# The last phase's first two groups: steps written out in the order of the first group's chain

## The chip, the cores and the metric

One NeuronCore of a Trainium2 chip runs the whole program. Time is the device time of one execution in microseconds (us). The engines are TensorE (PE, its weight loads PEld), VectorE (DVE), ScalarE (ACT), GpSimd (POOL) and SyncE (SP), each of which executes its own list in order; they meet at semaphores.

## The reference

Two layers, each a cross-attention-like mixer and a feed-forward part, on x of 64 x 64 x 256 (4096 rows of 256). The last phase computes the second layer:

```
x = x + tanh(g_xattn[1]) * L1_xattn(layernorm(x), ctx_2048)
x = x + tanh(g_ffn[1])   * L1_ffn(layernorm(x))

# L1_xattn, per row, with h_pooled from the context alone
gate_x = sigmoid(block_diag(x, w_input) + b);  gate_a = sigmoid(block_diag(x, w_a) + b)
log_a  = -8 * softplus(a_param) * gate_a;      a = exp(log_a)
y = a * h_pooled + x * gate_x * sqrt(1 - exp(2 * log_a))

# L1_ffn
hidden = silu(x @ W1.T) * (x @ W3.T);  out = fwht(hidden) / sqrt(1024) @ W2.T
```

The Hadamard transform is applied to W2 instead of to hidden; one half of it is done in the phase before (`half_rotated` in HBM), the other half (a 128 x 128 Hadamard matrix times four pieces of 512 columns) in this phase.

## The kernel before

Three phases follow each other: attention, the experts, and the function `gate_and_ffn`, which is the one that changes. In it the 4096 rows are 8 groups of 512 rows (GT = 4 tiles of 128). For each group the expert results are gathered from HBM by row index (two gathers a tile, `gather` on GpSimd) and added to x (`combine` on VectorE); then come the statistics (`stats_of`, VectorE), the reciprocal root (`rstd_of`, GpSimd), the shift (`shift_of`, VectorE), the normalized rows xn (`norm_of`, ScalarE), their transposition (`turn`, TensorE) and its split into high and low parts (`take_gate`, `low_gate`), the gate matmuls (`gates`), the two tanh (`tanhs`), the decay a (`decays`), clip and square (`square`, GpSimd), the root (`root`, ScalarE), the scaling of a with the pooled context (`scale`, GpSimd), y (`make_y`, VectorE), the turn back (`turn_back`, TensorE), `update` of x (VectorE), the second norm with the same functions under the key "ffn", and eight chunks of feed-forward products (`products`, `down`, and on the other engines `chunk`, `high`, `product`, `low`).

Every engine has a list of its own, written as loops over steps `st` from -2 to 7 and chunks m from 0 to 7: in step st the products of group st stand between the rest of the chain of group st + 1 and the beginning of group st + 2. The steps -2 and -1 have no products; they fill the pipeline with groups 0 and 1 in the order of a full step. Placed among them are the sums of the context for the pooled vector (`add_up`, TensorE, in eight parts of 512 KB: parts 0 to 4 ahead of everything, parts 5 to 7 behind the gates of group 0), the reduction of them (`select_pooled`, VectorE), and the second half of W2's rotation, in four pieces: `rotate` (TensorE) into one PSUM buffer, `take_rotated` (ScalarE), `rotated_low` (VectorE); a piece needs the one before to be taken. SyncE's list loads a_param, four small tensors, the eight parts of the context and last the half-rotated W2 (1 MB). GpSimd's list has the gathers of groups 0 and 1 ahead of all its steps.

Buffers tie the lists together too: t_ps holds what turn and turn_back write, xn is shared by both norms and all groups, and y_ps holds the context sums and the rotation before it takes the products of `down`.

Of the kernel before, what the change touches and what calls it, by code (L numbers as in the profile page):

```python
# [13 lines left out]
ALU = mybir.AluOpType  # L14
# [3 lines left out]
BATCH, CH, D = 64, 64, 256  # L18
TILES = BATCH * CH // P
# [1526 lines left out]
def gate_and_ffn(nc, dram, x, ident, tanh_gain, ys, result_at, shares, attn, half_rotated, w13, out):  # L1546
# [12 lines left out]
    with ExitStack() as ctx:  # L1559
# [89 lines left out]
        def is_group(j):  # L1649
            return 0 <= j < GROUPS  # L1650
# [3 lines left out]
        @block.sync  # L1654
        def _(sp):
            sp.dma_start(a_param[:], dram["a_param"]).then_inc(param_in, 16)
            for dst, src in ((gate_w[:], dram["gate_blocks"]), (bias[:], dram["gate_bias"]),
                             (hadamard[:], dram["hadamard"]), (head_mask[:], dram["head_mask"])):
                sp.dma_start(dst, src).then_inc(small_in, 16)
            rows = dram["ctx_2048"][0:BATCH, :, :].rearrange("(n b) c t -> (b c) n t", b=2)  # L1660
            per = TILES // PARTS
            for r in range(PARTS):
                sp.dma_start(context[:, per * r:per * r + per, :], rows[:, per * r:per * r + per, :])\
                    .then_inc(context_in[r], 16)
            sp.dma_start(w2_half[:], half_rotated).then_inc(w2_in, 16)
            rows = out.rearrange("(n b) c t -> (b c) n t", b=2)
            for g in range(GROUPS):
                sp.wait_ge(s["added"], g + 1)
                sp.dma_start(rows[:, GT * g:GT * g + GT, :], x[:, GT * g:GT * g + GT, :]).then_inc(out_stored, 16)
            sp.wait_ge(out_stored, 16 * GROUPS)  # L1670

        @block.gpsimd
        def _(pool):
            def gather(j):

                if j >= 2:
                    pool.wait_ge(s["combined"], 2 * GT * (j - 1))
                for q in range(2 * GT):
                    at, r = GT * j + q % GT, 2 * GT * (j % 2) + q
                    pool.indirect_dma_start(  # L1680
                        out=gathered[r][:], out_offset=None, in_=ys[:, :],
                        in_offset=bass.IndirectOffsetOnAxis(ap=result_at[:, q // GT, at:at + 1], axis=0))\
                        .then_inc(gather_in[r], 16)
# [27 lines left out]
                                                   .to_broadcast([P, per, CH]), ALU.mult)  # L1711
                last.then_inc(s["scaled"], 1)

            gather(0)
            nc.gpsimd.memset(half[:], -0.5).then_inc(s["half_set"], 1)
            nc.gpsimd.memset(ones[:], 1.0).then_inc(s["ones_set"], 1)
            pool.wait_ge(s["half_set"], 1)
            gather(1)
            for st in STEPS:
                if is_group(st + 1):  # L1720
                    square(st + 1)
                if is_group(st + 2):
                    rstd_of("gate", st + 2)
                if is_group(st + 1):
                    scale(st + 1)
                if is_group(st + 3) and st + 3 >= 2:
                    gather(st + 3)
                if is_group(st + 1):
                    rstd_of("ffn", st + 1)

        @block.scalar
        def _(act):
# [76 lines left out]
            act.wait_ge(s["bias_ready"], 1)  # L1809
            act.wait_ge(s["decay_ready"], 1)  # L1810
            act.wait_ge(s["ones_set"], 1)
            for st in STEPS:
                for m in range(CHUNKS):
                    if is_group(st):
                        chunk(st, m)
                        if m > 0:
                            high(st, m - 1)
                    if m == 0 and is_group(st + 1):
                        decays(st + 1)
                    if st == -1 and m in (1, 3):  # L1820
                        take_rotated(m // 2)
                    if m == 2 and is_group(st + 1):
                        root(st + 1)
                    if m == 3 and is_group(st + 2):
                        norm_of("gate", st + 2)
                    if m == 4 and is_group(st + 2):
                        take_gate(st + 2)
                    if st == -1 and m in (5, 6):
                        take_rotated(m - 3)
                    if m == 6 and is_group(st + 1):  # L1830
                        norm_of("ffn", st + 1)
                    if m == 7 and is_group(st + 1):
                        take_ffn(st + 1)
                if is_group(st):
                    high(st, CHUNKS - 1)
                if is_group(st + 2):
                    tanhs(st + 2)

        @block.vector
        def _(dve):  # L1840
            def combine(j, w):

                for t in range(GT):
                    n, r = GT * j + t, 2 * GT * (j % 2) + GT * w + t
                    dve.wait_ge(gather_in[r], 16 * (j // 2 + 1))
                    if w == 1:
                        dve.wait_ge(s["combined"], 2 * GT * j + t + 1)
                    nc.vector.scalar_tensor_tensor(out=x[:, n, :], in0=gathered[r][:], scalar=shares[:, w, n:n + 1],  # L1848
                                                   in1=x[:, n, :], op0=ALU.mult, op1=ALU.add).then_inc(s["combined"], 1)

            def stats_of(k, j):
                if k == "gate":
                    dve.wait_ge(s["combined"], 2 * GT * (j + 1))
                else:
                    dve.wait_ge(s["updated"], j + 1)
                for t in range(GT):
                    last = nc.vector.bn_stats(stats[k][:, t, :], x[:, GT * j + t, :])  # L1857
                last.then_inc(norm[k]["stats_raw"], 1)
                dve.wait_ge(norm[k]["stats_raw"], j + 1)
                wait_count(dve, norm[k]["eps_added"], j)  # L1860
                wait_alone(dve)
                for t in range(GT):
                    last = nc.vector.bn_aggr(mean_var[k][:, t, :], stats[k][:, t, :])
                last.then_inc(norm[k]["stats_done"], 1)
# [120 lines left out]
                nc.vector.tensor_reduce(pooled[:].rearrange("p h b -> p (h b)"), selected, AX_X, ALU.add)\  # L1985
                    .then_inc(s["pooled_ready"], 1)

            for st in STEPS:
                for m in range(CHUNKS):
                    if is_group(st):  # L1990
                        product(st, m)
                        if m > 0:
                            low(st, m - 1)
                    if m == 0 and is_group(st + 2):
                        combine(st + 2, 0)
                    if m == 1 and is_group(st - 1):
# [3 lines left out]
                    if m == 2 and is_group(st + 2):  # L2000
                        stats_of("gate", st + 2)
                    if m == 2 and is_group(st + 1):
                        if st + 1 == 0:
                            select_pooled()
                        use_gate(st + 1)
                    if st == -1 and m in (2, 3):
                        rotated_low(m - 2)
                    if st == -1 and m in (5, 6):
                        rotated_low(m - 3)
                    if m == 3 and is_group(st + 2):  # L2010
                        shift_of("gate", st + 2)
                    if m == 3 and is_group(st + 1):
# [7 lines left out]
                        shift_of("ffn", st + 1)  # L2020
                    if m == 7 and is_group(st + 1):
                        low_ffn(st + 1)
                if is_group(st):
                    low(st, CHUNKS - 1)
            add(GROUPS - 1)

        @block.tensor
        def _(pe):
            def turn(k, j):

                pe.wait_ge(norm[k]["xn_ready"], j + 1)
                if k == "gate":
                    wait_count(pe, s["lo_taken"], 2 * (j - 1))
                else:
                    pe.wait_ge(s["updated"], j + 1)
                for kc in range(2):
                    for t in range(GT):
                        last = nc.tensor.transpose(t_ps[:, kc, t * P:(t + 1) * P], xn[:, t, kc * P:(kc + 1) * P], ident[:])  # L2038
                    last.then_inc(s["turned_" + k], 1)

            def turn_back(j):

                pe.wait_ge(s["y_ready"], j + 1)
                if is_group(j + 1):
                    pe.wait_ge(s["gate_all_taken"], 2 * j + 4)
                else:
                    pe.wait_ge(s["lo_taken"], 2 * j)
# [63 lines left out]
                if parts[-1] == PARTS - 1:  # L2111
                    last.then_inc(s["pool_made"], 1)

            add_up(range(0, 5))
            pe.wait_ge(small_in, 64)
            pe.wait_ge(s["gate_split"], 1)
            for st in STEPS:
                if st == 0:
                    pe.wait_ge(s["rotated_low"], 4)
                if is_group(st):  # L2120
                    pe.wait_ge(s["lo_taken"], 2 * st + 2)
                for m in range(CHUNKS):
                    if is_group(st):
                        products(st, m)
                    if st == -1 and m in (1, 3):
                        rotate(m // 2)
                    if m == 4 and is_group(st + 2):
                        turn("gate", st + 2)
                    if m == 5 and is_group(st + 1):
                        turn_back(st + 1)  # L2130
                    if st == -1 and m in (5, 6):
                        rotate(m - 3)
                    if m == 7 and is_group(st + 1):
                        turn("ffn", st + 1)
                    if m >= 2 and is_group(st):
                        if st == 0 and m == 2:
                            pe.wait_ge(s["pooled_ready"], 1)
                        down(st, m - 2)
                    if m < 2 and is_group(st - 1):
                        down(st - 1, CHUNKS - 2 + m)  # L2140
                if is_group(st + 2):
                    gates(st + 2)
                if st == -2:
                    add_up(range(5, PARTS))
            for m in (CHUNKS - 2, CHUNKS - 1):
                down(GROUPS - 1, m)

# [107 lines left out]
```

## Time and profile before

| | us |
|---|---|
| median of three runs | 1501.66 (1500.9 to 1511.5) |
| profiled execution | 1497.75 |
| its span on the core | 1496.1 |
| TensorE busy | 1355.9 (91%) |
| VectorE, ScalarE, GpSimd busy | 918.5, 757.1, 615.2 |
| first instruction of the last phase's start shown below | 1099.71 |
| first feed-forward product of the last phase | 1172.11 |

All trace times are us from the start of the span. The granted clock is a share of TensorE's full 2.4 GHz; 0.50 is 1.2 GHz. An idle time is shown only where the profile has one, with what ended it.

### The profile page before, as it was taken

To read this page: it belongs to the slowest core of one execution; us is meant where nothing else is said; L and a number is where in the kernel's file an instruction comes from. 1 tells how busy PE (TensorE), PEld (TensorE's weight loads), DVE (VectorE), ACT (ScalarE), POOL (GpSimd) and SP (SyncE) were. 2 spreads that over 40 slices of the span, in tenths; PEclk is the share of its full clock that TensorE was granted. 3 is DMA by queue.
4 is the path that set the end of the run, shared out by engine and by line. 5 is a ranking of instruction groups with operands and counts; after the bars stand their busy time and mean duration, and the time that the engine had idled before them with its cause. 6 is when DMAs were issued, how large, how long until landed. Compare 5 with 4: busy or idle time off the path is not lost. (4 is left out here: it accounts for less than half of the span.)

```text
span 1496.1 us, 30809 instructions
## 1 busy us (share of the span) xinstructions
PE 1355.9 (91%) x9954; PEld 997.3 (67%) x9955; DVE 918.5 (61%) x1683; ACT 757.1 (51%) x1205; POOL 615.2 (41%) x722
## 2 busy tenths in 40 slices
PE   4899999999999849999898999999967799999998
PEld 2444444444444428888787888888865688888887
DVE  6788888888888348776554333333334566666653
ACT  0466777777777634432242333333314666666652
POOL 5455555555555016643465433200044344554220
PEclk9999999999999759999999999999965899999999
DMA  6122212121212023111554333211161011111000
GB/s 190 59 69 65 70 61 71 61 71 61 73 63 68 3 72 103 58 57 64 185 179 166 95 91 95 66 53 53 50 193 52 4 40 43 43 29 43 15 15 29
DMA packets 88015, 107.60 MB, mean 72 GB/s; under 512 B 10816, under 2 KB 78784, under 8 KB 87296
## 3 DMA queue, kind: packets, MB, share of 16 engines
q1 hardware_dynamic: 78192, 74.57, 15.7%
q0 software_dynamic: 9744, 31.99, 6.8%
q8 instruction: 47, 0.77, 0.2%
q14 instruction: 32, 0.26, 0.1%
HBM read 54.10 MB, written 25.03 MB: 53 GB/s over the span
## 5 line engine op out<-in xcount | busy, mean ns | idle before, releaser
L361 DVE TENSOR_REDUCE row_max<-s_ps 128x4 f32<-128x1024 f32 x256 | 312.6, 1222 | 61.0 <-PE s_ps L499 59.4
L417 ACT ACTIVATE e_t<-st_ps 128x1024 f32<-128x1024 f32 x256 | 262.1, 1024 | 143.2 <-PE st_ps L499 138.6
L515 PE MATMUL o_ps<-e_t,v_st 128*32 128x256 f32 x2048 | 169.4, 403 | 0.0
L499 PE MATMUL st_ps<-q_st,k_st 32*128 32x256 f32 x1024 | 132.3, 334 | 39.4 <-ACT e_t L417 15.2
L499 PEld LDWEIGHTS st_ps<-q_st,k_st 32*128 32x128 f32 x1024 | 81.0, 190 | 119.2 <-issue 76.4
L499 PE MATMUL s_ps<-k_st,q_st 32*128 32x256 f32 x1024 | 132.3, 340 | 7.9 <-DMA q_st<-q_part 6.7
L1680 POOL DMA_INDIRECT gathered_tail<-sorted_results,result_at x64 | 70.3, 1099 | 154.3 <-POOLq L2171 136.0
L1538 PE MATMUL y_ps_moe<-w_all_moe,xt_hi_moe 128*128 x568 | 113.5, 283 | 5.0 <-DVE xt_lo_moe L1356 5.0
L1362 DVE TENSOR_TENSOR h_all_moe<-silu_moe,u_ps_moe 128x512 f32<-128x512 f32 x71 | 48.8, 687 | 109.7 <-PE u_ps_moe L1516 109.7
L1917 DVE TENSOR_TENSOR h_all_tail<-silu_tail,u_ps_tail 128x512 f32<-128x512 f32 x64 | 43.9, 685 | 115.3 <-ACT silu_tail L1788 68.7
L1040 ACT COPY y_sb_moe<-y_ps_moe 128x256 f32<-128x256 f32 x71 | 26.4, 372 | 164.5 <-PE y_ps_moe L1538 164.5
L1516 PE MATMUL g_ps_moe<-w_all_moe,xt_hi_moe 128*128 x284 | 107.5, 420 | 0.0
L1516 PE MATMUL u_ps_moe<-w_all_moe,xt_hi_moe 128*128 x284 | 101.3, 397 | 0.0
L1538 PEld LDWEIGHTS y_ps_moe<-w_all_moe,xt_hi_moe 128*128 128x128 f32 x568 | 92.8, 190 | 8.7 <-issue 5.9
L499 PEld LDWEIGHTS s_ps<-k_st,q_st 32*128 32x128 f32 x1024 | 78.8, 192 | 13.3 <-DMA q_st<-q_part 7.1
L1352 DVE TENSOR_TENSOR xt_lo_moe<-t_ps_moe,xt_hi_moe 128x256 fp32r<-128x256 f32 x71 | 30.1, 424 | 92.3 <-ACT xt_hi_moe L1027 92.3
L878 POOL DMA_INDIRECT sorted_rows<-xn_moe,slots_moe x64 | 64.0, 1000 | 52.6 <-DVE slots_moe L1151 35.3
L1538 PE MATMUL y_ps_moe<-w_all_moe,xt_lo_moe 128*128 x284 | 80.2, 282 | 0.0
L1788 ACT ACTIVATE silu_tail<-g_ps_tail 128x512 f32<-128x512 f32 x64 | 38.0, 594 | 82.6 <-PE g_ps_tail L2076 82.4
L2088 PE MATMUL y_ps_tail<-w_hi_tail,h_hi_tail 128*128 128x256 f32 x256 | 73.6, 287 | 0.5 <-DVE h_lo_tail L1924 0.5
L1035 ACT ACTIVATE silu_moe<-g_ps_moe 128x512 f32<-128x512 f32 x71 | 42.5, 598 | 59.1 <-PE g_ps_moe L1516 59.1
L2088 PE MATMUL y_ps_tail<-w_hi_tail,h_lo_tail 128*128 128x256 f32 x256 | 71.6, 280 | 0.0
(323 smaller groups left out, 3507.1 us busy)
## 6 DMA issues: line engine op xcount, KB each, us to landing
k_st<-k_part SPq DMA_DIRECT2D x96, 128.0 KB, 2.1
q_st<-q_part SPq DMA_DIRECT2D x96, 128.0 KB
stage_moe<-in_experts POOLq DMA_DIRECT2D x21, 512.0 KB, 4.3
rows_in_moe<-sorted_rows SPq DMA_DIRECT2D x71, 128.0 KB, 2.1
sorted_results<-y_sb_moe SPq DMA_DIRECT2D x71, 128.0 KB, 1.7
c_in<-in_ctx SPq DMA_DIRECT2D x32, 128.0 KB, 2.2
xn_moe<-in_ctx SPq DMA_DIRECT2D x8, 512.0 KB
context_tail<-in_ctx SPq DMA_DIRECT2D x8, 512.0 KB, 9.1
```

Of the source, the lines that this page charges most:

```text
L361: nc.vector.tensor_reduce(out, s_ps[p % 2][:], AX_X, ALU.max).then_inc(s["max_taken"], 1)
L417: nc.scalar.activation(e_t[t % 4][:], st_ps[:], ACT.Exp, scale=float(DH) ** -0.5)\
L499: last = nc.tensor.matmul(out, w, moving, start=True, stop=True)
L515: last = nc.tensor.matmul(o_ps[32 * j:32 * j + 32, u % 2, :], v_st[r][:, half_, u * UH + j, :], e_t[(2 * u + j // 2) % 4][:, j % 2, half_, :],
L878: pool.indirect_dma_start(out=xs[:, :], out_offset=bass.IndirectOffsetOnAxis(ap=slots[:, w, GT * j + t:GT * j + t + 1], axis=0), in_=xn[j ...
L1035: nc.scalar.activation(silu[c % 2][:], g_ps[c % 2][:], ACT.Silu).then_inc(r2["silu_done"], 1)
L1362: nc.vector.tensor_tensor(h_all[c % 2][:], silu[c % 2][:], u_ps[c % 2][:], ALU.mult)\
L1516: last = nc.tensor.matmul(bank[c % 2][:], t[b][:, kc * P:(kc + 1) * P], w_flat[:, bass.ds(where + ((w * 3 + kc) * PIECE + base), FF)], sta ...
L1538: last = nc.tensor.matmul(y_ps[:, 2 * ((c - 1) % 2), :], h[:, m * P:(m + 1) * P], w_flat[:, bass.ds(where + ((w * 3 + 2) * PIECE + m * D), ...
L1680: pool.indirect_dma_start(out=gathered[r][:], out_offset=None, in_=ys[:, :], in_offset=bass.IndirectOffsetOnAxis(ap=result_at[:, q // GT, ...
L1917: nc.vector.tensor_tensor(h_all[m % 2][:], silu[m % 2][:], u_ps[n % 2][:], ALU.mult)\
L2088: last = nc.tensor.matmul(y_ps[:, t, :], h[:, m, t * P:(t + 1) * P], w[:, m * D:(m + 1) * D], start=(m == 0 and b == 0 and t % 2 == 0), st ...
```

## The change

The steps -2 and -1 go out of the loops (which now run over the groups 0 to 7) and are written out on each engine:

- SyncE: the first context part goes ahead of the four small tensors, W2 behind them, then the other seven parts.
- GpSimd: group 0's gathers are ordered by tile; group 1's are cut in three and five with the reciprocal root of group 0's first norm between them; group 2's in four and four with that of its second norm between; clip and square of group 0 are not there any more.
- TensorE: context part 0, then the four rotations with parts 1 to 3 between them, group 0's turn and gates, parts 4 to 7, the turn back of group 0, both turns, group 1's gates. The turn back of group 0 waits for group 0's copies alone; the turn of group 1 waits for the update of group 0, and the turn of group 0's second norm for group 1's copies.
- ScalarE: the four rotated pieces are taken first, then groups 0 and 1 in the order below.
- VectorE: the four low parts of the rotation first, then `combine_first` (additions and statistics tile by tile), and clip and square of group 0 in `square_first`.

```
 SyncE
+            load_context((0,))
             for dst, src in ((gate_w[:], ...
                 sp.dma_start(dst, src).then_inc(small_in, 16)
             sp.dma_start(w2_half[:], half_rotated).then_inc(w2_in, 16)
+            load_context(range(1, PARTS))
 GpSimd
-            gather(0)
+            gather(0, [GT * w + t for t in range(GT) for w in range(2)])
...
-            gather(1)
-            for st in STEPS:
+            gather(1, range(0, 3))
+            rstd_of("gate", 0)
+            gather(1, range(3, 2 * GT))
+            rstd_of("gate", 1)
+            scale(0)
+            gather(2, range(0, 4))
+            rstd_of("ffn", 0)
+            gather(2, range(4, 2 * GT))
+            for st in range(GROUPS):
 ScalarE
+            for n in range(4):
+                take_rotated(n)
+            norm_of("gate", 0)
+            take_gate(0)
+            tanhs(0)
+            decays(0)
+            root(0)
+            norm_of("gate", 1)
+            take_gate(1)
+            norm_of("ffn", 0)
+            take_ffn(0)
+            tanhs(1)
 VectorE
+            def combine_first():
+                for t in range(GT):
+                    for w in range(2):
+                        dve.wait_ge(gather_in[GT * w + t], 16)
+                        if w == 1:
+                            dve.wait_ge(s["combined"], 2 * t + 1)
+                        nc.vector.scalar_tensor_tensor(out=x[:, t, :], in0=gathered[GT * w + t][:], scalar=shares[:, w, t:t + 1],
+                                                       in1=x[:, t, :], op0=ALU.mult, op1=ALU.add).then_inc(s["combined"], 1)
+                    dve.wait_ge(s["combined"], 2 * t + 2)
+                    last = nc.vector.bn_stats(stats["gate"][:, t, :], x[:, t, :])
+                last.then_inc(norm["gate"]["stats_raw"], 1)
+                add_stats("gate", 0)
+
+            def square_first():
+                dve.wait_ge(s["a_done"], 2)
+                nc.vector.tensor_scalar(a[:], a[:], 1.0, None, ALU.min).then_inc(s["clipped"], 1)
+                dve.wait_ge(s["clipped"], 1)
+                nc.vector.tensor_tensor(rest[:], a[:], a[:], ALU.mult).then_inc(s["squared"], 1)
...
+            for n in range(4):
+                rotated_low(n)
+            combine_first()
+            shift_of("gate", 0)
+            low_gate(0)
+            combine(1, 0)
+            combine(1, 1)
+            stats_of("gate", 1)
+            use_gate(0)
+            square_first()
+            shift_of("gate", 1)
+            select_pooled()
+            make_y(0)
+            update(0)
+            stats_of("ffn", 0)
+            shift_of("ffn", 0)
+            low_gate(1)
+            low_ffn(0)
 TensorE
-            add_up(range(0, 5))
             pe.wait_ge(small_in, 64)
+            add_up(range(0, 1))
+            for n in range(4):
+                rotate(n)
+                if n < 3:
+                    add_up(range(n + 1, n + 2))
             pe.wait_ge(s["gate_split"], 1)
+            turn("gate", 0)
+            gates(0)
+            add_up(range(4, PARTS))
+            turn_back(0)
+            turn("gate", 1)
+            turn("ffn", 0)
+            gates(1)
 in turn, gate:      +  if j == 1: pe.wait_ge(s["updated"], 1)
 in turn, ffn:       +  if j == 0: pe.wait_ge(s["gate_all_taken"], 4)
 in turn_back:       +  if j == 0: pe.wait_ge(s["gate_all_taken"], 2)
```

## Rows read from the trace of the kernel before

**Rows 1.** Windows: stretch, length, busy of each engine (instructions), TensorE's clock, DMA share, GB/s.
```profile
1107.35:1124.58 17.23, 17.23 (x80) 17.14 (x80) 5.89 (x18) 1.76 (x4) 12.07 (x15) 0.50 1.04 353
1133.20:1136.80 3.60, 3.60 (x33) 3.52 (x32) 0.73 (x6) 2.78 (x4) 0.41 (x1) 0.97 0.00 0
...
1140.29:1145.83 5.54, 4.13 (x5) 0.98 (x5) 3.19 (x4) 3.03 (x3) 5.20 (x6) 0.50 0.00 0
...
1213.60:1254.70 41.10, 39.71 (x229) 33.78 (x229) 26.50 (x51) 26.03 (x42) 20.82 (x16) 1.00 0.13 39
```

**Rows 2.** Timeline of TensorE, 1105 to 1173: start, length, instruction, idle before.
```profile
1107.35 17.23 PE L2108 MATMUL y_ps_tail<-attn,context_tail 128*128 128x8 f32 x80 [11.96 <-DMA context_tail<-in_ctx]
...
1128.02 0.79 PE L2063 MATMUL g_ps_tail<-z_hi_tail,gate_hi_tail 128*128 128x512 f32 x1 [1.03 <-DVE z_lo_tail L1877]
...
1133.28 7.16 PE L2108 MATMUL y_ps_tail<-attn,context_tail 128*128 128x8 f32 x48
1140.29 2.06 PE L2098 MATMUL y_ps_tail<-w_half_tail,hadamard_tail 128*128 128x512 f32 x2
...
1152.78 1.94 PE L2050 MATMUL t_ps_tail<-ident,rest_tail 128*128 128x128 f32 x8 [1.38 <-ACT gated_tail L1749]
...
1157.83 1.13 PE L2098 MATMUL y_ps_tail<-w_half_tail,hadamard_tail 128*128 128x512 f32 x2 [1.41 <-DVE w_lo_tail L1975]
1164.77 1.97 PE L2038 MATMUL t_ps_tail<-ident,xn_tail 128*128 128x128 f32 x8 [5.81 <-ACT xn_tail L1737]
...
1172.11 0.47 PE L2076 MATMUL g_ps_tail<-xt_hi_tail,w_hi 128*128 128x512 f32 x1 [0.67 <-ACT tanh_x_tail L1760]
```

**Rows 3.** Timeline of VectorE, same stretch.
```profile
1115.47 0.48 DVE L1848 SCALAR_TENSOR_TENSOR x_sb<-gathered_tail,shares,x_sb 128x256 f32<-128x256 f32 x1 [0.25 <-DMA gathered_tail<-sorted_results,result_at]
...
1128.86 3.25 DVE L1848 SCALAR_TENSOR_TENSOR x_sb<-gathered_tail,shares,x_sb 128x256 f32<-128x256 f32 x8
...
1140.48 0.69 DVE L1981 TENSOR_TENSOR silu_tail<-y_ps_tail,head_mask_tail 128x512 f32<-128x512 f32 x1 [6.42 <-PE y_ps_tail L2108]
1141.20 0.69 DVE L1985 TENSOR_REDUCE pooled_tail<-silu_tail 128x128 f32<-128x512 f32 x1
...
1143.02 0.69 DVE L1975 SCALAR_TENSOR_TENSOR w_lo_tail<-y_ps_tail,w_hi_tail 128x512 fp32r<-128x512 f32 x1
...
1148.43 1.23 DVE L1901 TENSOR_TENSOR rest_tail<-rest_tail,a_tail 128x1024 f32<-128x1024 f32 x1
...
1157.70 1.27 DVE L1907 SCALAR_TENSOR_TENSOR x_sb<-t_ps_tail,tanh_gain,x_sb 128x1024 f32<-128x1024 f32 x1
...
1160.51 0.38 DVE L1863 BATCH_NORM_AGGREGATE mean_var_ffn_tail<-stats_ffn_tail 128x2 f32<-128x6 f32 x4
```

**Rows 4.** Timeline of ScalarE: the first xn and that of the second norm.
```profile
1122.82 2.07 ACT L1737 ACTIVATE xn_tail<-x_sb,shift_gate_tail,rstd_gate_tail 128x256 f32<-128x256 f32 x4 [17.92 <-DVE shift_gate_tail L1870]
...
1162.65 2.07 ACT L1737 ACTIVATE xn_tail<-x_sb,shift_ffn_tail,rstd_ffn_tail 128x256 f32<-128x256 f32 x4 [3.05 <-DVE shift_ffn_tail L1870]
```

**Rows 5.** Timeline of GpSimd: last gather of group 1, clip, square, two scalings.
```profile
1120.13 0.96 POOL L1680 DMA_INDIRECT gathered_tail<-sorted_results,result_at  x1 [0.30 <-issue]
...
1136.38 2.78 POOL L1698 TENSOR_SCALAR a_tail<-a_tail 128x1024 f32<-128x1024 f32 x1 [13.88 <-ACT a_tail L1767]
1139.25 1.89 POOL L1701 TENSOR_TENSOR rest_tail<-a_tail 128x1024 f32<-128x1024 f32 x1
...
1142.55 2.37 POOL L1710 TENSOR_TENSOR a_tail<-a_tail,pooled_tail 128x512 f32<-128x512 f32 x2
...
1189.64 3.10 POOL L1710 TENSOR_TENSOR a_tail<-a_tail,pooled_tail 128x512 f32<-128x512 f32 x2
```

**Rows 6.** Timeline of SyncE's queue: issue of the context's eight parts and of W2.
```profile
1101.99 9.76 SPq L1663 DMA_DIRECT2D context_tail<-in_ctx  x8
1111.79 1.98 SPq L1665 DMA_DIRECT2D w_half_tail<-half_rotated  x1
```

**Rows 7.** DMA issues, 1099 to 1130: count, KB each, median us from issue to landing.
```profile
w_half_tail<-half_rotated SPq DMA_DIRECT2D x1, 1024.0 KB, 14.7
```

More of the change, by code:

```diff
@@ L1656, in _, with load_context @@
             sp.dma_start(a_param[:], dram["a_param"]).then_inc(param_in, 16)
+            rows = dram["ctx_2048"][0:BATCH, :, :].rearrange("(n b) c t -> (b c) n t", b=2)
+            per = TILES // PARTS
+            def load_context(parts):
+                for r in parts:
+                    sp.dma_start(context[:, per * r:per * r + per, :], rows[:, per * r:per * r + per, :])\
+                        .then_inc(context_in[r], 16)
+            load_context((0,))
             for dst, src in ((gate_w[:], dram["gate_blocks"]), (bias[:], dram["gate_bias"]),
@@ L1659, in _ @@
                 sp.dma_start(dst, src).then_inc(small_in, 16)
[L1660 to L1664, printed above, removed]
             sp.dma_start(w2_half[:], half_rotated).then_inc(w2_in, 16)
+            load_context(range(1, PARTS))
             rows = out.rearrange("(n b) c t -> (b c) n t", b=2)
@@ L1673, in _, with gather @@
         def _(pool):
-            def gather(j):
+            def gather(j, qs=range(2 * GT)):
                 if j >= 2:
                     pool.wait_ge(s["combined"], 2 * GT * (j - 1))
-                for q in range(2 * GT):
+                for q in qs:
                     at, r = GT * j + q % GT, 2 * GT * (j % 2) + q
@@ L1811, in _ @@
             act.wait_ge(s["ones_set"], 1)
-            for st in STEPS:
+            for n in range(4):
[10 more added lines that the diff above has]
+            tanhs(1)
+            for st in range(GROUPS):
                 for m in range(CHUNKS):
[L1814 to L1817, printed above, removed]
+                    chunk(st, m)
+                    if m > 0:
+                        high(st, m - 1)
                     if m == 0 and is_group(st + 1):
                         decays(st + 1)
-                    if st == -1 and m in (1, 3):
-                        take_rotated(m // 2)
                     if m == 2 and is_group(st + 1):
@@ L1827, in _ @@
                         take_gate(st + 2)
-                    if st == -1 and m in (5, 6):
-                        take_rotated(m - 3)
                     if m == 6 and is_group(st + 1):
@@ L1833, in _ @@
                         take_ffn(st + 1)
-                if is_group(st):
-                    high(st, CHUNKS - 1)
+                high(st, CHUNKS - 1)
                 if is_group(st + 2):
@@ L1858, in stats_of, with add_stats @@
                 last.then_inc(norm[k]["stats_raw"], 1)
+                add_stats(k, j)
+            def add_stats(k, j):
                 dve.wait_ge(norm[k]["stats_raw"], j + 1)
@@ L1986, in select_pooled @@
                     .then_inc(s["pooled_ready"], 1)
-            for st in STEPS:
+            for n in range(4):
[16 more added lines that the diff above has]
+            low_ffn(0)
+            for st in range(GROUPS):
                 for m in range(CHUNKS):
[L1990 to L1993, printed above, removed]
+                    product(st, m)
+                    if m > 0:
+                        low(st, m - 1)
                     if m == 0 and is_group(st + 2):
@@ L2002, in _ @@
                     if m == 2 and is_group(st + 1):
-                        if st + 1 == 0:
-                            select_pooled()
                         use_gate(st + 1)
[L2006 to L2009, printed above, removed]
                     if m == 3 and is_group(st + 2):
@@ L2022, in _ @@
                         low_ffn(st + 1)
-                if is_group(st):
-                    low(st, CHUNKS - 1)
+                low(st, CHUNKS - 1)
             add(GROUPS - 1)
@@ L2032, in turn @@
                 if k == "gate":
+                    if j == 1:
+                        pe.wait_ge(s["updated"], 1)
                     wait_count(pe, s["lo_taken"], 2 * (j - 1))
@@ L2035, in turn @@
                     pe.wait_ge(s["updated"], j + 1)
+                    if j == 0:
+                        pe.wait_ge(s["gate_all_taken"], 4)
                 for kc in range(2):
@@ L2043, in turn_back @@
                 pe.wait_ge(s["y_ready"], j + 1)
-                if is_group(j + 1):
+                if j == 0:
+                    pe.wait_ge(s["gate_all_taken"], 2)
+                elif is_group(j + 1):
                     pe.wait_ge(s["gate_all_taken"], 2 * j + 4)
@@ L2112, in add_up @@
                     last.then_inc(s["pool_made"], 1)
-            add_up(range(0, 5))
             pe.wait_ge(small_in, 64)
-            pe.wait_ge(s["gate_split"], 1)
[L2117 to L2121, printed above, removed]
+            add_up(range(0, 1))
[3 more added lines that the diff above has]
+                    add_up(range(n + 1, n + 2))
+            pe.wait_ge(s["gate_split"], 1)
+            turn("gate", 0)
[5 more added lines that the diff above has]
+            gates(1)
+            for st in range(GROUPS):
+                pe.wait_ge(s["lo_taken"], 2 * st + 2)
                 for m in range(CHUNKS):
[L2123 to L2126, printed above, removed]
+                    products(st, m)
                     if m == 4 and is_group(st + 2):
@@ L2130, in _ @@
                         turn_back(st + 1)
-                    if st == -1 and m in (5, 6):
-                        rotate(m - 3)
                     if m == 7 and is_group(st + 1):
                         turn("ffn", st + 1)
-                    if m >= 2 and is_group(st):
+                    if m >= 2:
                         if st == 0 and m == 2:
@@ L2142, in _ @@
                     gates(st + 2)
-                if st == -2:
-                    add_up(range(5, PARTS))
             for m in (CHUNKS - 2, CHUNKS - 1):
```

## The prediction

> **What bounds the kernel now.** I read the windows first. In the last phase TensorE sets the pace: a step takes 41.1 us, of which TensorE is busy 39.7 at the full granted clock (1.00, 2.4 GHz) [rows 1]. The change does not touch what a step does, so all eight stay as they are. What it touches is the start of the phase, from the first context sum at 1107.35 to the first matmul of the feed-forward products at 1172.11 [rows 2]. There TensorE is not the bound by its work: it is slow (0.50, that is 1.2 GHz) and waits. So I went through the timelines of the four engines and followed the first group. Its last gathered tile is added at 1115.47 [rows 3]. Then VectorE has the statistics, but GpSimd is still issuing the second group's gathers until 1121.09 [rows 5], so the normalized rows (xn) are ready only at 1124.89 [rows 4]. From there to 1172.11 the chain runs through gates, the rest of the context sums, the pooled vector, y, the turn back, the update, the second norm and the gates of group 1: 47.2 us, with some of it spent behind rotations that stand in between. The prologue's length is this chain, and the sum below is a new date for xn and a new length from xn to the first product.
>
> **Part 1, the rotation in front: the new date of xn.** In the new order VectorE does all four rotated_low before combine_first, and TensorE interleaves four rotate with the context sums 1 to 3 before it turns group 0. VectorE executes in order; so nothing of the first group can start before the fourth piece of W2 is rotated, however early its gathers land. The first group's own work is what queues behind that wait.
>
> When does W2 land? Before, it was the last of the load queue: issued at 1111.79, landed 14.7 later, at 1126.5 [rows 6, 7]. The first context part (0.5 MB) and the small tensors ahead of it had landed when the first context sum began, 1107.35. So 3.5 MB of context and 1 MB of W2 landed in 19.1 us, 0.235 MB a us beside the gathers. In the new order the same small tensors and the first part go ahead, in another order, and W2 follows: 1107.35 + 1/0.235 = 1111.6. Bounds: with the whole 353 GB/s of that stretch [rows 1] it would be 1110.4; with the same 14.7 us from issue to landing as before, after an issue near 1102.5 (first context issue before at 1101.99 [rows 6], half a us each), 1117.2. I take 1111.6, since it follows from the bytes ahead of it. Further parts then land every 2.1 us, which TensorE at its pace never has to wait for.
>
> Then TensorE: a rotation took 2.06 at the low clock, and a context part 17.23/5 = 3.45 [rows 2]. Four rotations and the three parts between them: 8.24 + 10.35 = 18.6 us, so the last one ends at 1130.2. ScalarE and VectorE follow each within 3.42 us of its start (1140.29 to the end of the low part at 1143.71, [rows 2, 3]); their share is shorter than the 3.45 of the context part that stands between, so only the last counts: VectorE is free at 1131.6.
>
> The clock is the choice in this. In 17.23 us of context sums TensorE was busy 17.23 and the granted clock was 0.50; in the stretch with two rotations and gaps between, 0.50 too [rows 1]. It was high (0.97) right behind the gates, twelve wide matmuls end to end. The new front alternates the first two kinds, so I keep the low clock. The Trainium skill, "TensorE: Matmul & The Clock Gate" (What's actually happening), says that the gate's setting follows how busy the array has recently been; by this alone a front without idle time would run at 2.4 GHz, and the sum would be that of rival B. The context sums are busy time that did not raise it, so here the trace does not bear the rule out as I read it.
>
> combine_first: eight additions (3.25 in a row without waits), four statistics (1.5, from the update's end at 1158.97 to 1160.51) and the aggregation, 0.38 [rows 3] make 5.2 if nothing waits. As each second addition and each statistic waits for the instruction just before it, an addition counts its full 0.48 and a hand-over; I take 6.1. From the aggregation's end to the end of xn it was 3.83 for the second norm (1160.89 to 1164.72, [rows 3, 4]), with GpSimd free, as it now is: only three gathers of group 1 stand ahead of it. So xn is at 1131.6 + 6.1 + 3.8 = 1141.5, against 1124.89: **16.6 us later**. What the new order gains here, GpSimd's reciprocal root ahead of the gathers, is worth some 3 us by itself and is swallowed.
>
> **Part 2, from xn to the first product.** With xn at 0: first gate matmul at 3.1, gates done and the context sums started at 8.4 [rows 2]. Four parts now stand here, not three: 48 matmuls took 7.16 with the clock up for the first half, 16 more at 0.215 make 10.6; they end at 19.0. Mask and reduction, 0.04 + 1.41 [rows 3]: pooled at 20.4. The scaling on GpSimd took 2.37 once and 3.10 with VectorE busy beside it [rows 5]; VectorE's first half of y is beside it now, and I take 2.9: 23.4. Last add of y, 1.23: 24.6. The turn back no longer waits for group 1's copies (it did, until 1152.78): 26.6. From the update's start to the turn of the second norm 7.07 (1157.70 to 1164.77), from that to the first product 7.34: **41.1 us, against 47.2**. So 6.1 us come back, out of the rotations two and three and the wait before the turn back.
>
> What costs nothing: clip and square leave GpSimd (1136.38 to 1141.14, [rows 5]). On VectorE the square is at most 1.23, by the row of the add of the same tile [rows 3]; no row shows the clip there, so it costs 0 to 1.23. They end near 14, the root near 15.5, and y needs the pooled vector, 20.4: the context sums hide both, by five us. The second group's remaining five gathers wait behind the reciprocal root of the first: issued from about 1139 at 1.27 each, done at 1145.5, wanted on VectorE before 1151. Four of the third group's gathers now stand ahead of the second reciprocal root (5.1 after the scaling, 28.5, wanted at 29.9), the other four end at 36.5, before the first step. The turn and copies of group 1 (27.9 to about 31) end just before ScalarE is wanted for the second norm at 31.4; late by one copy they would cost half a us. The small tensors behind the first context part delay gate_lo by about a us, with ten to spare.
>
> **Sum.** 16.6 - 6.1 = **+10.5 us**: first product at 1182.6. The profiled execution took 1497.75 (span 1496.1 and 1.65 around it), giving 1508.3. It lies 3.9 below the median of the three runs, and I forecast on the median: 1501.66 + 10.5 = **1512.2**, slower by 0.7%. A measurement of this kernel can tell about 1% (15.0 us) from no change, so this counts as the same. By the bound of W2's landing at 1110.4 it is 1511.0; the smaller unknowns (additions 0.9, scaling 0.7, phase of the clock behind the gates 2) make plus or minus 3.
>
> **Rivals.** B, the clock rises in front. Rotations of 1.13 (the one at 1157.83) and context parts of 16 x 0.109 = 1.75 (33 matmuls in 3.60 at 0.97) are then limited in part by the landing of parts 1 to 3 (1113.7, 1115.9, 1118.0): the last rotation ends at 1122.4, 7.8 earlier, and the time is 1504.4. For it: TensorE has no idle time there. Against: [rows 1]. Chance 0.14.
>
> C, the rotation hides under the gathers, as the new order supposes. Then the first group starts when its last gather lands, as now: 1115.47, plus 0.48, 0.85 and 3.83, xn at 1120.6, first product at 1161.7, **1491.3**. It needs VectorE free by 1115.5, so at the low clock W2 in place before its load is even issued, and at the high one by about 1104. Chance 0.05.
>
> D, slower by over 1%: W2 lands late in front. The front hangs on the landing alone; each us of it is a us of the end, since all four rotations and three parts follow it. It decides from 1116.1 on (4.5 over my value). With the 14.7 us of before it is 1117.2, and the time 1517.8. For it: the queue had that latency, and gathers still compete. Against: then five more context parts lay ahead of it. Chance 0.13.
>
> **How the numbers follow.** The forecast has 0.68, B 0.14, C 0.05, D 0.13. The range goes from B with 2 us of slack, 1502, to D with one, 1519; C is left out. Faster by over 1% needs more than C alone: 0.03. Slower by over 1%: D and the upper edge of the forecast (the 6.1 of part 2 not coming back would give 1518), 0.17. The same: 0.80.
>
> **What would show it.** In the new trace: W2's first rotation near 1111.6; rotations 5.5 us apart at a granted clock of 0.50; the first addition of group 0 at 1131.6 with VectorE idle before it for the rotation; xn of group 0 at 1141.5; the first product about 41 us after it; steps of 41.1 thereafter. Rotations 3 us apart mean B; a first rotation at 1116 or later, D; additions at 1115, C. If xn comes as said and the products come 47 us behind it, part 2 was wrong. Steps that are not 41.1 would mean that the start reaches further than I supposed.

## The result, and the profile after

The changed kernel takes 1512.99 us (median of 20 runs, 1505.38 to 1522.13) against 1505.74 of the kernel before in the same series (20 runs): ratio 1.0049, 95% interval 1.003 to 1.0067, that is 4.5 to 10.1 us slower. The profiled execution has a span of 1505.2, 9.1 above the one of before.

The timeline of TensorE in the changed kernel, where [rows 2] showed the kernel before (here and below: start, length, instruction, idle before it):

```profile
1106.99 3.58 PE L2165 MATMUL y_ps_tail<-attn,context_tail 128*128 128x8 f32 x16 [11.36 <-DMA head_mask_tail<-in_head_mask]
1110.42 2.06 PE L2155 MATMUL y_ps_tail<-w_half_tail,hadamard_tail 128*128 128x512 f32 x2
1112.27 3.42 PE L2165 MATMUL y_ps_tail<-attn,context_tail 128*128 128x8 f32 x16
1115.55 2.06 PE L2155 MATMUL y_ps_tail<-w_half_tail,hadamard_tail 128*128 128x512 f32 x2
...
1125.79 2.06 PE L2155 MATMUL y_ps_tail<-w_half_tail,hadamard_tail 128*128 128x512 f32 x2
1139.44 1.94 PE L2093 MATMUL t_ps_tail<-ident,xn_tail 128*128 128x128 f32 x8 [11.60 <-ACT xn_tail L1749]
...
1146.98 11.34 PE L2165 MATMUL y_ps_tail<-attn,context_tail 128*128 128x8 f32 x64
1164.19 1.97 PE L2107 MATMUL t_ps_tail<-ident,rest_tail 128*128 128x128 f32 x8 [5.87 <-DVE rest_tail L1942]
...
1180.22 0.47 PE L2133 MATMUL g_ps_tail<-xt_hi_tail,w_hi 128*128 128x512 f32 x1 [1.40 <-ACT tanh_x_tail L1772]
```

VectorE in the same stretch, against [rows 3] (the last row is the first use of the root in y):

```profile
1113.23 0.69 DVE L2016 SCALAR_TENSOR_TENSOR w_lo_tail<-y_ps_tail,w_hi_tail 128x512 fp32r<-128x512 f32 x1 [4.96 <-issue]
1118.27 0.69 DVE L2016 SCALAR_TENSOR_TENSOR w_lo_tail<-y_ps_tail,w_hi_tail 128x512 fp32r<-128x512 f32 x1 [4.35 <-ACT w_hi_tail L1818]
1123.38 0.69 DVE L2016 SCALAR_TENSOR_TENSOR w_lo_tail<-y_ps_tail,w_hi_tail 128x512 fp32r<-128x512 f32 x1 [4.43 <-ACT w_hi_tail L1818]
1128.51 0.69 DVE L2016 SCALAR_TENSOR_TENSOR w_lo_tail<-y_ps_tail,w_hi_tail 128x512 fp32r<-128x512 f32 x1 [4.43 <-ACT w_hi_tail L1818]
1129.11 1.08 DVE L1876 SCALAR_TENSOR_TENSOR x_sb<-gathered_tail,shares,x_sb 128x256 f32<-128x256 f32 x2
...
1135.06 0.38 DVE L1904 BATCH_NORM_AGGREGATE mean_var_gate_tail<-stats_gate_tail 128x2 f32<-128x6 f32 x4
1137.02 0.16 DVE L1911 SCALAR_TENSOR_TENSOR shift_gate_tail<-mean_var_gate_tail,rstd_gate_tail 128x4 f32<-128x4 f32 x1 [1.58 <-POOL rstd_gate_tail L1698]
...
1150.03 0.69 DVE L1885 TENSOR_SCALAR a_tail<-a_tail 128x1024 f32<-128x1024 f32 x1 [0.33 <-ACT a_tail L1779]
1150.75 1.22 DVE L1887 TENSOR_TENSOR rest_tail<-a_tail 128x1024 f32<-128x1024 f32 x1
...
1159.68 1.22 DVE L1938 SCALAR_TENSOR_TENSOR rest_tail<-gated_tail,rest_tail 128x1024 f32<-128x1024 f32 x1
```

Read them together. TensorE goes from context part to rotation and back without an idle time until 1127.85, and then has nothing to do for 11.6 us, waiting for xn. VectorE does four short low parts with over four us of idle time before each, and its first addition of group 0 stands directly behind the fourth, at 1129.11. The last such addition began at 1115.47 before [rows 3]. So the later xn is this hold, and what VectorE, GpSimd and ScalarE do with group 0 then (ten us, to the end of xn at 1139.29, from the ScalarE row below) is what TensorE waits for.

```profile
1137.22 2.07 ACT L1749 ACTIVATE xn_tail<-x_sb,shift_gate_tail,rstd_gate_tail 128x256 f32<-128x256 f32 x4 [8.75 <-DVE shift_gate_tail L1911]
...
1152.01 1.15 ACT L1785 ACTIVATE rest_tail<-rest_tail,ones_tail 128x1024 f32<-128x1024 f32 x1 [0.72 <-DVE rest_tail L1887]
```

The windows of the changed kernel (as in [rows 1]: stretch, length, busy of PE, PEld, DVE, ACT, POOL, clock, DMA share, GB/s): the front, and three stretches of the first step.

```profile
1106.99:1127.85 20.86, 20.85 (x72) 16.05 (x72) 3.32 (x6) 1.79 (x3) 5.90 (x8) 0.50 0.76 251
...
1198.00:1201.00 3.00, 0.18 (x2) 0.01 (x1) 2.00 (x3) 2.14 (x5) 2.86 (x2) 0.95 0.00 0
1201.00:1204.40 3.40, 3.40 (x17) 3.40 (x18) 3.16 (x5) 2.98 (x6) 3.06 (x2) 0.54 0.13 35
1204.50:1222.00 17.50, 17.32 (x103) 14.83 (x103) 9.14 (x20) 7.50 (x15) 7.42 (x9) 1.00 0.19 54
```

TensorE was busy 20.85 of 20.86 us in the front, at 1.2 GHz throughout. The last three rows are a smaller matter: in the first step TensorE waited 2.8 us for group 2's xn, as it did before, but this time the clock stood at 0.54 for the next 3.4 us. That step took 42.45 us instead of 41.49. The end of the wait in the kernel before, the window of its whole first step, and the end of the wait in the changed kernel:

```profile
1192.87 1.09 PE L2038 MATMUL t_ps_tail<-ident,xn_tail 128*128 128x128 f32 x8 [2.81 <-ACT xn_tail L1737]
1171.10:1213.60 42.50, 37.65 (x206) 30.83 (x205) 26.57 (x50) 28.04 (x45) 20.58 (x16) 1.00 0.09 26
1200.99 1.97 PE L2093 MATMUL t_ps_tail<-ident,xn_tail 128*128 128x128 f32 x8 [2.82 <-ACT xn_tail L1749]
```

### The profile page after: what moved, and what is told of

Read it like the earlier page. It is cut to its first block and busy times, and to the rows that moved or that the text cites. A ratio compares the mean times of both kernels' runs of the same rounds, so it can differ in the third digit from the quotient of the medians.

```text
span 1505.2 us, 30811 instructions
## 1 busy us (share of the span) xinstructions
PE 1347.6 (90%) x9954; PEld 994.1 (66%) x9955; DVE 919.5 (61%) x1685; ACT 756.2 (50%) x1205; POOL 611.1 (41%) x720
## 5 line engine op out<-in xcount | busy, mean ns | idle before, releaser
L515 PE MATMUL o_ps<-e_t,v_st 128*32 128x256 f32 x2048 | 164.5, 393 | 0.0
```

The costliest lines, as they stand in the source:

```text
L515: last = nc.tensor.matmul(o_ps[32 * j:32 * j + 32, u % 2, :], v_st[r][:, half_, u * UH + j, :], e_t[(2 * u + j // 2) % 4][:, j % 2, half_, :],
```

## The experiments

The phases before the last one end at dates that vary by some us between executions, so the dates here are counted from the issue of the last phase's first load (1099.71 in the kernel before, 1099.95 in the changed one). They are read from the timeline of one execution of each kernel; the ratios come from the timed runs. "First rotation" is its start, "xn of group 0" the end of xn, and "first product" the start of the first feed-forward matmul.

| kernel | first rotation | last low part done | xn of group 0 | first product | xn to product | ratio to before (95%) |
|---|---|---|---|---|---|---|
| before | 40.6 | 61.8 | 25.2 | 72.4 | 47.2 | |
| changed | 10.5 | 29.3 | 39.3 | 80.3 | 40.9 | 1.0049 (1.003 to 1.0067) |
| rotations together | 12.8 | 27.4 | 37.5 | 78.8 | 41.3 | 1.0003 (0.9978 to 1.0027) |
| rotation behind | 40.1 | 63.6 | 21.1 | 61.4 | 40.2 | 0.9909 (0.9879 to 0.994) |
| W2 last | 22.5 | 41.3 | 51.4 | 92.6 | 41.3 | 1.0143 (1.0094 to 1.0191) |
| square on GpSimd | 10.2 | 29.0 | 39.1 | 79.9 | 40.8 | 1.0073 (1.0042 to 1.0104) |
| front alone | 10.5 | 30.5 | 39.4 | 83.1 | 43.6 | 1.0096 (1.0065 to 1.0127) |
| additions first | 9.8 | 31.4 | 32.6 | 73.9 | 41.3 | 1.0005 (0.9973 to 1.0037) |
| rotations doubled | 10.6 | 36.2 | 46.3 | 87.3 | 41.0 | none: one execution only (1516.51 us) |

**Rotations together.** On TensorE of the changed kernel:

```
             add_up(range(0, 1))
             for n in range(4):
                 rotate(n)
-                if n < 3:
-                    add_up(range(n + 1, n + 2))
+            add_up(range(1, 4))
```

> The changed kernel, but TensorE runs the four rotations one behind the other and the context parts 1 to 3 behind them; nothing else moves. My theory: VectorE is held by the last rotation, and the three context parts between the rotations are on that path. Then rotations are 3.4 to 3.5 us apart (rotation, copy, low part, as in the kernel before) and not 5.1, VectorE is free about 5 us earlier (near 1124 and not 1129.2), the context parts fit in the 11.6 us in which TensorE waited for xn, and the first product comes at about 1175.2, 5 us before the 1180.2 of the changed kernel and 3 behind the 1172.1 of the kernel before. Rival 1, W2's landing decides: the first rotation would wait longer and the last one would not move by more than 1 us; first product at 1179 to 1180. Rival 2, the clock rises once the rotations stand together: rotations of 1.1 us, some 3 us apart, first product near 1173.

TensorE's timeline:

```profile
1120.99 2.05 PE L2155 MATMUL y_ps_tail<-w_half_tail,hadamard_tail 128*128 128x512 f32 x2
1125.24 2.08 PE L2155 MATMUL y_ps_tail<-w_half_tail,hadamard_tail 128*128 128x512 f32 x2 [2.19 <-DVE w_lo_tail L2016]
1128.72 2.08 PE L2155 MATMUL y_ps_tail<-w_half_tail,hadamard_tail 128*128 128x512 f32 x2 [1.41 <-DVE w_lo_tail L2016]
1132.21 2.07 PE L2155 MATMUL y_ps_tail<-w_half_tail,hadamard_tail 128*128 128x512 f32 x2 [1.41 <-DVE w_lo_tail L2016]
1134.08 10.25 PE L2165 MATMUL y_ps_tail<-attn,context_tail 128*128 128x8 f32 x48
1145.90 1.94 PE L2093 MATMUL t_ps_tail<-ident,xn_tail 128*128 128x128 f32 x8 [1.57 <-ACT xn_tail L1749]
```

The spacing fell from 5.1 to 4.2, 3.5 and 3.5, and the three parts went into the wait for xn, of which 1.57 are left. From first rotation to first product it is 66.0 us against 69.8. The 5 us were not all there: the first spacing kept 0.8, and in this execution the front began 2.3 later (the small tensors landed 9.3 after the first load instead of 7.0). The clock stayed at the low level, the rotations at 2.05 to 2.08. The ratio, 1.0003, means between 3.3 us less and 4.1 more than the kernel before, where this trace has its first product 6.4 later; without the 2.3 of the late landing that is 4.1, its edge. So the context parts between the rotations were on the path, and in this order W2's landing was not (no rotation waited for it).

**Rotation behind.** The written-out order kept, the rotation taken out of the front (ScalarE's take_rotated and VectorE's rotated_low follow in the same places; make_y is cut in two so that a low part fits between). The new lists, shortened:

```
 SyncE:    w2_half last
 TensorE:  add_up(range(0, 4)); turn("gate", 0); gates(0); add_up(range(4, PARTS))
+          rotate(0); rotate(1); turn_back(0); turn("gate", 1); rotate(2)
+          turn("ffn", 0); gates(1); rotate(3)
```

> The changed kernel's written-out order, but with the rotation behind: W2 last in the load queue, context parts 0 to 3 in a row, group 0's turn and gates, parts 4 to 7, then rotations 0 and 1 in the wait for y, rotation 2 behind group 1's turn, rotation 3 behind group 1's gates. My theory: nothing is wrong with the order but the front; xn of group 0 at about 1120.7 (gathers at 1115.5, statistics, reciprocal root ahead of the gathers), context sums done near 1141, first product 1161 to 1164, that is 8 to 11 us before the kernel before and 16 to 19 before the changed one; ratio to the kernel before 0.993 to 0.995. Rival, the written-out order itself costs (four parts behind the gates, waits across groups): the first product stays at 1172 or later and the ratio at 1.00 or above.

VectorE's last addition of group 0 and its aggregation, then TensorE from there on:

```profile
1115.03 0.48 DVE L1878 SCALAR_TENSOR_TENSOR x_sb<-gathered_tail,shares,x_sb 128x256 f32<-128x256 f32 x1 [0.64 <-DMA gathered_tail<-sorted_results,result_at]
...
1116.08 0.38 DVE L1906 BATCH_NORM_AGGREGATE mean_var_gate_tail<-stats_gate_tail 128x2 f32<-128x6 f32 x4
```

```profile
1106.96 13.82 PE L2175 MATMUL y_ps_tail<-attn,context_tail 128*128 128x8 f32 x64 [12.01 <-DMA head_mask_tail<-in_head_mask]
1120.63 1.95 PE L2103 MATMUL t_ps_tail<-ident,xn_tail 128*128 128x128 f32 x8
1128.70 10.77 PE L2175 MATMUL y_ps_tail<-attn,context_tail 128*128 128x8 f32 x64
1139.33 2.05 PE L2165 MATMUL y_ps_tail<-w_half_tail,hadamard_tail 128*128 128x512 f32 x2
1142.80 2.08 PE L2165 MATMUL y_ps_tail<-w_half_tail,hadamard_tail 128*128 128x512 f32 x2 [1.41 <-DVE w_lo_tail L2023]
1145.35 1.97 PE L2117 MATMUL t_ps_tail<-ident,rest_tail 128*128 128x128 f32 x8 [0.47 <-DVE rest_tail L1949]
```

xn comes 18.2 us earlier than in the changed kernel and 4.1 earlier than before; TensorE has no idle time from 1106.96 to the turn of group 0. Two rotations now stand in the wait for y, of which 0.47 are left before the turn back; from the end of the context sums to the turn back it is 5.88, and it was 5.87 in the changed kernel without rotations there, so they cost nothing. First product 11.0 us before that of the kernel before, 18.9 before that of the changed one: this version beats both; it takes about 0.9% less than the kernel before (interval 0.6 to 1.2%). The written-out order is not what costs.

**W2 last.** The only edit: `sp.dma_start(w2_half...)` behind all eight context parts.

> The changed kernel with only the load order put back: W2 behind all eight context parts. It tells what the front hangs on. My theory (and the late-landing rival of the prediction): each us of W2's landing is a us of the end. W2 lands near 1126, the first rotation waits for it (1110.4 in the changed kernel), everything behind moves by about 15.5 us, and the first product comes near 1196; the time is some 23 us above the kernel before. Rival, the front is bound by the context parts or by VectorE's other work and the landing has slack: the first product moves by much less than the landing, under 8 us.

```profile
1127.33 2.08 PE L2155 MATMUL y_ps_tail<-w_half_tail,hadamard_tail 128*128 128x512 f32 x2 [12.58 <-DMA w_half_tail<-half_rotated]
```

The first rotation waited 12.58 us for the landing and came 12.0 later than in the changed kernel; the first product came 12.4 later. The landing was 12.7 us after the issue and not 14.7, so the size was overstated, but the exchange is one for one.

**Square on GpSimd.** `square(0)` ahead of `rstd_of("gate", 1)` on GpSimd, `square_first()` left out on VectorE.

> The changed kernel with clip and square of group 0 back on GpSimd, ahead of the second group's reciprocal root. My theory: they are hidden by the context sums (1.9 us on VectorE against some 5 on GpSimd, with over 6 us of wait for the pooled vector behind the root); first product within 0.5 us of 1180.2 and no difference in time. Rival, the move to VectorE is worth what it saves: first product about 2.5 to 3 us later.

79.9 against 80.3, and the intervals of the two ratios overlap: hidden, as said. GpSimd's two took 2.79 and 1.89, VectorE's 0.69 and 1.22 (rows above).

**Front alone.** The kernel before with the new load order and, ahead of its steps, TensorE's front as in the changed kernel, four take_rotated on ScalarE and four rotated_low on VectorE; the rotations taken out of step -1.

> The kernel before with one part of the change alone: the new load order and the rotation in front (on TensorE between the context parts 0 to 3, on ScalarE and VectorE ahead of all steps), part 4 behind it; the steps -2 and -1 stay as loops without their rotations. Dates are counted from the issue of the phase's first load, since the phases before vary by some us (first product at 72.4 in the kernel before, 80.3 in the changed one). My theory: the front alone makes the loss. xn of group 0 comes some 13 to 15 us later than in the kernel before (25.2 there) and the first product at 78 to 80; the order of the steps gives back a few us by having no rotations between. Ratio about 1.004. Rival, the written-out steps make the loss: first product at 72 to 74 and ratio 1.00.

```profile
1127.14 0.69 DVE L1978 SCALAR_TENSOR_TENSOR w_lo_tail<-y_ps_tail,w_hi_tail 128x512 fp32r<-128x512 f32 x1 [4.43 <-ACT w_hi_tail L1811]
1127.75 3.25 DVE L1851 SCALAR_TENSOR_TENSOR x_sb<-gathered_tail,shares,x_sb 128x256 f32<-128x256 f32 x8
```

xn 14.2 later, as said; but the first product came at 83.1, three behind what I had written: without the rotations between, the old steps gave back 3.6, and the dates I had written imply some seven. That xn has the date of the changed kernel is chance: the third rotation came 1.2 us late in this execution, and from the last low part to xn the old order, eight additions in a row, took 8.9 where the tile-by-tile one took 10.1. The 2.7 us between 43.6 and the changed kernel's 40.9 are what the written-out order gives behind xn with the same front. In this trace the front alone makes more than the whole loss (10.7 at the first product against 7.9); the two ratios overlap, so the timed runs do not show the difference.

**Additions first.** On VectorE of the changed kernel:

```
-            for n in range(4):
-                rotated_low(n)
             combine_first()
+            rotated_low(0)
             shift_of("gate", 0)
+            for n in range(1, 4):
+                rotated_low(n)
```

> The changed kernel with one edit on VectorE: combine_first stands ahead of the rotation's low parts, and the shift behind the first of them. TensorE's and ScalarE's lists stay. It tells whose list holds the first group. My theory: VectorE's list held the additions, statistics and reciprocal root (some 8 us of work) behind the last rotation; now they run beside the rotations (first low part about 2 us later, near the end of the additions), and xn waits for ScalarE's four copies alone: xn 6 to 8 us earlier than in the changed kernel (39.3 after the phase's first load there), first product at 72.5 to 74.5 instead of 80.3, ratio to the kernel before about 1.000. Rival, TensorE's and ScalarE's lists hold it all the same: xn within 1 us, first product at 79 to 81.

VectorE's shift for group 0, then ScalarE's fourth copy and xn:

```profile
1119.10 0.16 DVE L1911 SCALAR_TENSOR_TENSOR shift_gate_tail<-mean_var_gate_tail,rstd_gate_tail 128x4 f32<-128x4 f32 x1 [1.01 <-POOL rstd_gate_tail L1698]
```

```profile
1130.50 0.60 ACT L1818 ACTIVATE w_hi_tail<-y_ps_tail 128x512 fp32r<-128x512 f32 x1 [4.52 <-PE y_ps_tail L2156]
1130.99 2.06 ACT L1749 ACTIVATE xn_tail<-x_sb,shift_gate_tail,rstd_gate_tail 128x256 f32<-128x256 f32 x4
```

xn at 32.6, first product at 73.9, the ratio back at 1.00: 6.4 us from the order of calls in one list. What is left of the hold is ScalarE's: all that xn needs was there at 1119.26, but xn began at 1130.99, 0.49 after the start of the fourth copy, which stands ahead of it in ScalarE's list.

**Rotations doubled.** A second, identical matmul behind each rotation's.

> The changed kernel with each rotation's matmul issued twice into the same place (the same result): the suspected cost doubled. My theory: all four stand on the path and the clock stays low, so the spacing of the rotations grows from 5.1 to 7.0 us, VectorE is held 7.4 us longer, and the first product comes at about 87.7 after the phase's first load (80.3 in the changed kernel). Rival 1, the rotations are hidden behind landings: no move. Rival 2, the clock is taken up by the longer wide stretches: granted clock above 0.6 in the front and a growth of under 3 us, or even a gain.

```profile
1109.11:1136.80 27.69, 27.68 (x80) 18.87 (x80) 3.30 (x6) 1.79 (x3) 5.90 (x8) 0.50 0.57 189
```

Spacing 6.8, first product 7.0 later, clock 0.50 in the whole front: all four rotations are on the path at the low clock.

## Why the prediction held

By steps. The mechanism is the one forecast: VectorE's list holds group 0 behind the fourth rotation (shown by the additions put first: 6.4 us back), TensorE's context parts stand in that path (3.8 us back with the rotations together), and each us of the landing is one of the end from the point where it binds (12.4 for 12.0). What the forecast did not name is ScalarE's list, which holds group 0 as well: of the 18.2 us by which xn comes later than with the rotation behind, the additions put first give back 6.7, and the other 11.5 remain with the copies ahead of xn.

**Part 1** was too large: xn 14.4 later in the trace, not 16.6. Two terms were mis-sized. W2 had landed by 1110.4, when TensorE reached it, and not at 1111.6; the rate of 0.235 MB a us, averaged over the landing of all the parts beside the gathers, was too low for 1 MB right behind the first part (at the 353 GB/s of the bound it would be 1110.3, which I wrote as 1110.4). And the rotations followed each other at 5.12 and not 5.51, since in the timeline a rotation's record overlaps the next one's by 0.21 and a context part's by 0.14, and a part took 3.42 and not 3.45: three times 0.39. The two terms make 1.2 each. The additions (6.2 from 1129.20 to 1135.44, forecast 6.1) and the way to xn (3.85, forecast 3.8) were right.

**Part 2**, 41.1, measured 40.93. Inside it the context sums took 11.34 instead of 10.6, the scaling 2.95 instead of 2.9. Clip and square cost nothing: the root ended at 1153.16 and VectorE first used it at 1159.68, 6.5 us later, where I had five. The 3 us that I gave GpSimd's reciprocal root ahead of the gathers are seen with the rotation behind: from the aggregation's end to the end of xn it is 3.9 us there, and it was 7.0 in the kernel before.

**The steps** were forecast as unchanged; the first took 1.0 longer through the low clock behind its wait. This goes with the written-out steps: in the profiled executions of all seven kernels that have them, the first step took 42.35 to 42.92 us, with the clock at 0.53 to 0.67 in the 3.4 us behind the same wait; in the two that keep the loops, the kernel before and the one with the front alone, it took 41.49 and 41.30, with the clock at 1.00. From first product to end the seven took 324.8 to 326.1, the two 324.0 and 323.7. So here the start reaches about 1 us further than I supposed; why the clock falls in the one and not in the other is not shown.

So +10.5 was forecast, +8.1 stood at the first product, +9.1 in the profiled span, and 7.3 between the medians of the timed runs. That the forecast median, 1512.2, lies within 1 us of the measured 1512.99 is luck: the change was put 3.2 too high, and the three runs that it was added to had a median 4.1 below the 1505.74 of the series.

**The rivals.** B fell: the clock stayed at 0.50 in the front, even with the rotations doubled. The Trainium skill's rule in "TensorE: Matmul & The Clock Gate" (What's actually happening), that recent busy-ness sets the gate, does not agree with this trace if busy means that instructions leave no idle time: 20.85 of 20.86 us. C needed VectorE free by 1115.5; the version with the rotation behind has it so, and gets a first product 61.4 after the phase's first load, where C's 1161.7 is 62.0. D's mechanism is real (W2 last) but did not happen: W2 was there when TensorE came to it.

## What to carry to other kernels

Work that is ready early but needs a chain over three engines is not free in front: in lists executed in order, it holds everything behind it, however early the rest's data land. Put it where the slowest engine would wait anyway, and look on each engine's list separately at what stands behind the wait: here VectorE's and ScalarE's lists both held group 0, and mending one gave back only a part. An order that is right in its later part can hide how much its front costs; try the two parts apart. Here the written-out order with the rotation behind brought the first product 11.0 us forward, and the rotation in front cost 18.9.

## What the runs showed that I had not expected

The clock stayed at 1.2 GHz through 27.7 us in which TensorE had no idle time, more than half of it in 512-column matmuls. The same 2.8 us of waiting in the first step left the clock at 1.00 in the two kernels with loops and at 0.53 to 0.67 for 3.4 us in the seven with written-out steps. And the last phase's first load was issued between 1097.4 and 1108.5 in nine profiled executions of kernels that are identical up to there, which is more than the change itself makes.
